# A graph and transformer kernel: a lighter first stretch, k/v sums beside the lookups, W_self in the edge loop, gathers into 36 row slots

## The chip, the cores and the metric

The kernel runs on one core of one Trainium2 chip. The metric is the device time of one execution in microseconds, as the median of several runs. One further execution was recorded by the profiler; every duration of a single instruction below comes from it.

## What is computed

Nodes x are 6250 x 256 and there are 100,000 edges sorted by destination. After a layer norm of x (xn), three parts follow:

```python
# graph attention: z = xn W_func^T, h_s = xn W_self^T
e = leaky_relu(a_src . z[src] + a_dst . z[dst] + a_edge . edge_attr)
alpha = softmax of e over the edges of one destination
gnn = relu(h_s + sum(alpha * z[src])) (+ xn)
# linear attention over all nodes, per head of 32
q = phi(xn Wq + bq); k = phi(xn Wk + bk); v = xn Wv + bv    # phi(t) = max(t, 0) + min(exp(t), 1)
kv = k^T v; ks = sum k; att = (q kv) / (q ks + 1e-6)
mix = LN(y + relu(y W1 + b1) W2 + b2), y = LN(xn + att Wo + bo)
# mixture of 6 experts, 2 for each node, on the normalised sum of both
```

## The kernel before, in words

Nodes are worked on in 25 groups of 250 (GROUPS, two blocks of R = 125 rows), since 6250 has no factor 128. An edge tile holds 125 edges; 450 steps (STEPS) of two tiles each cover all edges and blocks, 18 steps for each of the 25 turns of the edge loop (ZS = 18, HS = 3 parts of CS = 6 steps, QS = 75 parts in all). The order on each engine is the order of the code; semaphores hold the engines together. SyncE (SP) issues all plain DMAs from one queue, GpSimd (POOL) the indirect ones.

1. **First stretch**, one loop over the 25 groups. SyncE's `pass1` loads x, stores xn_rows, loads two chunks of edge features `attr_s` (125 x 1024 each), stores the columns xnT_d (128 x 500) and the scores s1_d, s2_d. VectorE (DVE) does statistics and norm (`p1_statistics`, `p1_norm`), TensorE (PE) transposes and then multiplies for scores, k and v (`products`), ScalarE (ACT) copies and does the exp, VectorE builds phi(k) (`p1_kv`, `p1_min`, `p1_phi`), TensorE sums k^T v in PSUM (`kv_sum`). GpSimd multiplies the edge chunks by awe (L559, and an add at L566 for one of them), VectorE reduces them to the edge sums ew_n (`p1_edges`, L1361). Then ew_n is stored to ew_d.
2. **Lookup stage**, 25 turns of three lookups. The scores of each edge's ends are found with one-hots: SyncE loads `lr_bc` (750 KB, the same for all 128 partitions), VectorE's `one_hots` (L1468) compares 3000 bf16 elements, TensorE multiplies the one-hots with the scores (48 small matmuls a lookup), GpSimd's `away` (L584) subtracts high parts, VectorE's `select` (L1450 to L1460) picks and adds. `self_part` on TensorE does xn W_self in the same loop, `self_copy` on ScalarE copies it, SyncE stores it to self_rows.
3. **Softmax**. GpSimd first gathers the edge sums from ew_d (L595), then begins with the row gathers of stage 4. VectorE scans 75 x 1500 scores.
4. **Edge loop**, 25 turns of 18 steps, together with the attention and feed-forward part of one group. For each step GpSimd gathers two tiles of 125 rows of xn_rows by index (L605, L621, L645), VectorE makes two weighted one-hots (L1658), TensorE multiplies (`step`), VectorE adds the block to acc (L1670). Gathered rows lie in `ring` (12 row slots, one for each tile of a part) and, for the first turns, in `ring0`, 36 slots of the memory `wexp`; from the fourth turn on `wexp` holds the expert weights, which SyncE loads at that turn. The gathers of part q wait in the ring for the steps of part q-1.
5. **Groups, router, experts**. SyncE's `rows_in` loads self_rows, xn_rows and mix_rows of a group; GpSimd and VectorE build the sum, TensorE routes, rows are sorted by expert, 65 tiles go through the experts, and rows are gathered back. Of the last turn of the edge loop, VectorE's `m_last` writes the last mix_rows, and VectorE waits for that store before stage 5.

## Time and profile before

| what | value |
|---|---|
| median of 3 runs | 2783.02 us (2782.51 to 2783.15) |
| profiled execution | 2780.47 us |
| its span, first to last instruction | 2778.4 us |
| granted TensorE clock, mean | 0.827 |
| busy: PE, DVE, ACT, POOL | 2029.3, 1635.5, 415.9, 1701.4 us |
| DMA moved | 384.95 MB, mean 139 GB/s |
| indirect gathers of rows, L645 | 792, mean 1240 ns, 4.3 us to landing |

The busy times are sums over stages with different limits, so they say little by themselves; the rows below take the stages one by one. Times in rows are microseconds from the span's start. Behind a row of the timeline, in brackets, is how long the engine had been idle and what ended that. A granted clock of 1.0 stands for 2.4 GHz and 0.5 for 1.2 GHz; means lie between.

### The profile page before, as it was taken

The numbers are of one execution on the slowest core, as the hardware profiler recorded it, in microseconds if no ns is written. First come the engines' busy times: TensorE is split into PE (matmuls) and PEld (weight loads), VectorE is DVE, ScalarE is ACT, GpSimd is POOL, SyncE is SP. The second block draws the span as 40 slices with busy tenths as digits, with TensorE's granted clock in tenths as the row PEclk, the third lists the DMA queues.
The fourth block names the chain that finished last, engine by engine and source line by source line (L and its number), as shares of the span: only waits on it lengthen the run. The fifth ranks groups of instructions, "written<-read, shape, count | busy, mean of one in ns | idle before, by whom it ended". The sixth has DMA issues, their size and how long they took to land.

```text
span 2778.4 us, 39696 instructions
## 1 busy us (share of the span) xinstructions
PE 2029.3 (73%) x11033; PEld 1584.9 (57%) x11033; DVE 1635.5 (59%) x3955; ACT 415.9 (15%) x1034; POOL 1701.4 (61%) x1328
## 2 busy tenths in 40 slices
PE   4666667775577777877788778777876555999993
PEld 1222256664466655655566566656654444888882
DVE  3555588899576656665666566566644545225353
ACT  1111100000111011101110111011101111433330
POOL 3444443336886888888888888888884074606064
PEclk8777767776798978888888888888887776999996
DMA  5333357774346444444444444444442243536363
GB/s 162 138 142 140 141 198 252 252 250 129 103 123 176 130 115 127 131 119 115 131 127 119 115 129 129 119 116 123 131 118 95 85 142 96 155 92 182 112 186 95
DMA packets 309598, 384.95 MB, mean 139 GB/s; under 512 B 112453, under 2 KB 259616, under 8 KB 309535
## 3 DMA queue, kind: packets, MB, share of 16 engines
q1 hardware_dynamic: 167966, 240.51, 26.2%
q0 software_dynamic: 141568, 143.66, 20.9%
q8 instruction: 32, 0.52, 0.1%
q14 instruction: 32, 0.25, 0.0%
HBM read 298.09 MB, written 84.76 MB: 138 GB/s over the span
## 4 chain that ended last, share of the span: by engine, by line
PE 28%; issue 22%; POOL 16%; DVE 15%; DMA 13%; DVEq 3%; ACT 1%; SPq 1%; POOLq 0%; ACTq 0%
PE bank L696 27%; POOL ring L645 7%; DMA ring<-xn_rows,idx_slot 7%; DMA work<-xn_rows 5%; POOL acc L559 2%; POOL wexp L605 2%; DVEq L1490 2%; DVE work L1450 2%; DVE a_s L1458 2%; POOL wexp L621 1%; POOL acc L566 1%; DVE onehot L1658 1%; SPq L327 1%; PE bank L1029 1%; POOL g_all L683 1%
## 5 line engine op out<-in xcount | busy, mean ns | idle before, releaser
L645 POOL DMA_INDIRECT ring<-xn_rows,idx_slot x792 | 982.1, 1240 | 257.1 <-issue 217.9
L696 PE MATMUL bank<-ring,onehot 125*125 125x257 f32 x1632 | 517.9, 459 | 277.5 <-DVE acc L1670 122.1
L696 PEld LDWEIGHTS bank<-ring,onehot 125*125 125x125 f32 x1632 | 344.4, 223 | 419.1 <-DVE onehot L1658 182.4
L1670 DVE TENSOR_TENSOR acc<-bank,acc 125x257 f32 x450 | 190.7, 424 | 413.4 <-PE bank L696 333.6
L1658 DVE TENSOR_SCALAR onehot<-iota_r,a_rel,a_hi 125x125 f32<-125x125 f32 x900 | 283.4, 378 | 0.0
L683 POOL DMA_INDIRECT g_all<-y_d,work x100 | 127.8, 1278 | 228.0 <-DMA y_d<-g_all 124.1
L696 PE MATMUL bank<-g_all 128*128 128x256 f32 x1040 | 237.8, 382 | 8.9 <-DVE g_all L1902 4.3
L559 POOL TENSOR_TENSOR acc<-acc,awe 125x1024 f32<-125x1024 f32 x50 | 117.3, 2346 | 164.5 <-DMA acc<-in_attr 161.9
L696 PEld LDWEIGHTS bank<-g_all 128*128 128x128 f32 x1040 | 193.5, 191 | 35.1 <-issue 6.3
L584 POOL TENSOR_TENSOR work<-iota_h,a_hi 125x588 f32<-125x588 f32 x75 | 103.0, 1375 | 177.6 <-DVE a_u L1460 176.6
L673 POOL DMA_INDIRECT sorted_d<-acc,work x100 | 121.5, 1215 | 127.7 <-issue 70.1
L696 PE MATMUL bank<-work,w_s 128*128 128x250 f32 x800 | 188.9, 379 | 0.9 <-ACT work L1135 0.8
L696 PE MATMUL bank<-w_s,work 128*125 128x256 f32 x800 | 184.1, 384 | 0.0
L696 PE MATMUL bank<-s_p,wexp 128*128 128x49 bf16 (+1 forms) x3600 | 121.7, 188 | 73.6 <-DVE wexp L1468 73.3
L696 PEld LDWEIGHTS bank<-w_s,work 128*125 128x125 f32 x800 | 153.4, 192 | 24.7
L696 PEld LDWEIGHTS bank<-work,w_s 128*128 128x128 f32 x800 | 154.7, 194 | 21.7 <-ACT work L1135 1.0
L696 PEld LDWEIGHTS bank<-s_p,wexp 128*128 128x128 bf16 (+1 forms) x3600 | 117.9, 103 | 85.1 <-issue 71.6
L696 PE MATMUL bank<-work 128*125 128x512 f32 (+2 forms) x404 | 154.3, 542 | 11.1 <-DVE work L1323 5.7
L1883 DVE TENSOR_TENSOR g_all<-bank,g_all 128x512 f32<-128x512 f32 x65 | 44.8, 690 | 190.1 <-PE bank L696 190.1
L1142 ACT ACTIVATE work<-bank,b_c 128x250 f32<-128x250 f32 x200 | 91.5, 470 | 412.8 <-PE bank L696 412.4
L696 PEld LDWEIGHTS bank<-work 128*125 128x125 f32 (+2 forms) x404 | 77.8, 231 | 103.0 <-issue 90.5
L696 PE MATMUL bank<-work,u_s 128*2 128x250 f32 x100 | 45.5, 609 | 114.7 <-ACT work L1096 114.7
(262 smaller groups left out, 3080.4 us busy)
## 6 DMA issues: line engine op xcount, KB each, us to landing
wexp<-lr_d SPq DMA_DIRECT2D x75, 750.0 KB, 5.1
acc<-in_attr SPq DMA_DIRECT2D x50, 500.0 KB
g_all<-sorted_d SPq DMA_DIRECT2D x65, 256.0 KB, 3.9
y_d<-g_all SPq DMA_DIRECT2D x65, 256.0 KB, 2.9
ring<-xn_rows,idx_slot POOLq DMA_INDIRECT x792, 4.3
work<-xnT_d SPq DMA_DIRECT2D x50, 250.0 KB, 5.3
work<-xn_rows SPq DMA_DIRECT2D x50, 250.0 KB
sorted_d<-spare SPq DMA_DIRECT2D x48, 256.0 KB, 7.2
```

The costliest lines, as they stand in the source:

```text
L559: ins = pool.tensor_tensor(attr_s[:, h], attr_s[:, h], awe[:, None, :].to_broadcast([R, CHUNK, ED]), ALU.mult)
L584: pool.tensor_tensor(away[:, h, :].rearrange("p (j n) -> p j n", n=HIS), iota_h[:, None, :].to_broadcast([R, JS, HIS]), a_hi[:, bass.ds(p, ...
L605: pool.indirect_dma_start(ring0[:, q * JS + j, 0:D], None, xn_rows, bass.IndirectOffsetOnAxis(ap=a_src[:, q, j:j + 1], axis=0)).then_inc(s ...
L645: pool.indirect_dma_start(ring[:, 2 * c + k, 0:D], None, xn_rows, bass.IndirectOffsetOnAxis(ap=idx_slot[:, h, 2 * c + k:2 * c + k + 1], ax ...
L673: pool.indirect_dma_start(sorted_d[p], bass.IndirectOffsetOnAxis(ap=rt_i[:, b, k:k + 1], axis=0), accv[:, b, 0:D], None).then_inc(s(f"sent ...
L683: pool.indirect_dma_start(o_in[b % 4][:, k], None, y_d[p], bass.IndirectOffsetOnAxis(ap=rt_i[:, b, k:k + 1], axis=0)).then_inc(s(f"rows_in ...
L696: return pe.matmul(o, l, r, start=first, stop=last_, **kw)
L1142: act.activation(m_h[:, f], bank[5 + h][:, 0:GROUP], ACT.Relu, bias=b1_c[:, f:f + 1]).then_inc(s("m_hread"), 1)
L1450: own.did(v.scalar_tensor_tensor(sel[:, a * CS:(a + 1) * CS, :], away[:, h, a * CS * HIS:(a + 1) * CS * HIS].rearrange("p (j n) -> p j n", ...
L1458: own.did(v.tensor_reduce(a_s[:, 0, :], sel, AX.X, ALU.add))
L1658: v.tensor_scalar(onehot[:, 2 * (z % CS) + k, :], iota_r[:], at(a_rel), at(a_p), ALU.is_equal, ALU.mult).then_inc(s("onehot"), 1)
L1670: v.tensor_tensor(to, bank[3 + z % 2][0:R, 0:D + 1], to, ALU.add).then_inc(s("summed"), 1)
```

## The change

- In the first stretch the k and v work is gone, and only one edge chunk per group is left. x is loaded into six buffers and normalised in place (`n_x`), the columns and scores have two buffers each. The loops of SyncE, GpSimd, VectorE and ScalarE are written out.
- In the lookup stage, `kv_part` and `kv_sum` stand on TensorE (with the bias as a matmul of one row), `kv_parts` on ScalarE, `kv_phi` on VectorE, and the other 25 edge chunks: `attr_times` on GpSimd behind three `away`, `p1_edges` on VectorE behind three selects. The store of ew_d comes at the end of the stage; W_self is gone from it.
- In the edge loop, TensorE does `self_part(i + 1)` behind `attention(i + 1)`, ScalarE `self_copy(i + 1)` behind `m_queries(i + 1)`.
- All 900 row gathers are written out by `step_rows`, into 36 slots (18 steps) of `wexp`, with one semaphore for three steps. The expert weights are loaded when step 450 is done.

```diff
-            def pass1(g, more):
-                sp.wait_ge(s("normed"), g + 1)
-                if more:
-                    load("p1_x", p_x, rows_of(x, g + 1))
-                load("p1_xn_out", rows_of(xn_rows, g), p_xn)
-                for h in range(2):
-                    freed(sp, s(f"attr_used{h}"), g)
-                    load(f"half_in{h}", attr_s[:, h], attr_v[bass.ds(g * 2 + h, 1)].rearrange("c p k f -> (c p) k f"))
...
+            for g in range(LN):
+                x_in(g)
...
+            for g in range(GROUPS):
                 sp.wait_ge(s("normed"), g + 1)
+                load(f"rows_out{g % LN}", rows_of(xn_rows, g), n_x[g % LN])
+                if g > 1:
+                    columns_out(g - 2)
+                    if g - 2 + LN < GROUPS:
+                        x_in(g - 2 + LN)
+                if g > 2:
+                    scores_out(g - 3)
+                if 2 <= g < GROUPS:
+                    attr_in(g)
...
+            for i in range(QS // HS):
+                body_with_attr(i)
+            sp.wait_ge(s("attr_used"), HALVES)
+            load("ew_out", ew_d.rearrange("t e -> (t e)").rearrange("(p k) -> p k", p=R), ew_n)
...
+            sp.wait_ge(s("stepped"), STEPS)
+            for l, t in enumerate((ew1, ew2, ew3)):
+                for e in range(EXPERTS):
+                    load("wexp_in", wexpv[:, l, e], cols(t[e]))
             mix_out(GROUPS - 1)
...
+            def step_rows(n):
+                z = n % ZS
+                freed(pool, s("stepped"), n - ZS + 1)
+                for k in range(2):
+                    j = 2 * (n % CS) + k
+                    pool.indirect_dma_start(ring[:, 2 * z + k, 0:D], None, xn_rows,
+                                            bass.IndirectOffsetOnAxis(ap=a_src[:, n // CS, j:j + 1], axis=0)
+                                            ).then_inc(s(f"rows_in{z // 3}"), 16)
...
+            def kv_part(g, j):
+                pe.wait_ge(s("k_in"), 16 * (g + 1))
+                freed(pe, s("p1_v"), 2 * g + j)
+                mm(bank[0][0:R, :], ones_row[:, 0:R], bkv_r[:], True, False)
+                for c in range(2):
+                    last = mm(bank[0][0:R, :], xnT_in[:, c, j * R:(j + 1) * R], wkv_s[:, c, :], False, c == 1)
+                last.then_inc(s("p1_kv"), 1)
+            def kv_sum(g, j):
+                pe.wait_ge(s("p1_phi"), 2 * g + j + 1)
+                pe.wait_ge(s("p1_v"), 2 * g + j + 1)
...
+            def kv_phi(g):
+                for j in range(2):
+                    v.wait_ge(s("p1_exp"), 4 * g + 2 * j + 2)
+                    v.scalar_tensor_tensor(p_phi[:, j], p_exp[:, j], 1.0, p_phi[:, j], ALU.min, ALU.add).then_inc(s("p1_phi"), 1)
...
-            repeated(v, QS // HS - 1, body)
-            body(QS // HS - 1, False)
+            for i in range(QS // HS):
+                body(i, i + 1 < QS // HS)
+                p1_edges(GROUPS + i)
+                kv_phi(i)
```

SyncE's queue in the loop of the first stretch, before (ISA and register rows set addresses and waits of the loop; the whole loop stands here):

```order
33 L327 DMA work<-in_x 125x2x256
34 L327 ISA
35 L327 DMA xn_rows<-work 125x2x256
36 L327 ISA
37 L327 DMA acc<-in_attr 125x1024
38 L327 ISA
39 L327 DMA acc<-in_attr 125x1024
40 L327 DMA xnT_d<-work 128x500
41 L327 ISA
42 L327 DMA s_d<-work 1x250 x2
```

and one group of the same place now:

```order
45 L326 DMA xn_rows<-work 125x2x256
46 L326 DMA xnT_d<-work 128x500
47 L326 DMA work<-in_x 125x2x256
48 L326 DMA s_d<-work 1x250 x2
49 L326 DMA acc<-in_attr 125x1024
```

One of two edge chunks left the group; the columns stored are those of two groups back, and the x loaded is that of four groups ahead.

VectorE in the lookup stage, from one one-hot (L1468) to the next but one, before:

```order
125 L1468 TENSOR_SCALAR wexp<-wexp,iota_p 128x3000
126 L1446 REGISTER_ALU
127 L1450 SCALAR_TENSOR_TENSOR work<-work,bank 125x294 x2
128 L1455 TENSOR_REDUCE a_s<-bank 125x12
129 L72 REGISTER_ALU
130 L1458 TENSOR_REDUCE a_s<-work 125x12
131 L72 REGISTER_ALU
132 L1460 ISA
133 L1460 TENSOR_TENSOR a_u<-a_s 125x12
134 L81 REGISTER_ALU
135 L1468 TENSOR_SCALAR wexp<-wexp,iota_p 128x3000
```

and now, at the turn from one group to the next (L1408 is the one-hot, L1320 the reduce of an edge chunk, L1428 `kv_phi`):

```order
210 L1408 TENSOR_SCALAR wexp<-wexp,iota_p 128x3000
211 L1390 SCALAR_TENSOR_TENSOR work<-work,bank 125x294 x2
212 L1395 TENSOR_REDUCE a_s<-bank 125x12
213 L1398 TENSOR_REDUCE a_s<-work 125x12
214 L1400 TENSOR_TENSOR a_u<-a_s 125x12
215 L1320 TENSOR_REDUCE acc<-acc 125x16
216 L1428 SCALAR_TENSOR_TENSOR work<-work 125x256 x2
217 L1408 TENSOR_SCALAR wexp<-wexp,iota_p 128x3000
```

Three instructions came in between the third select of a group and the next one-hot, and the register instructions left.

TensorE in the loop of the lookup stage, now, from the turn of the loop to the first lookup (before, the four matmuls of `self_part`, 125x256, stood behind the first lookup and nothing ahead of it):

```order
68 L680 MATMUL bank<-bkv_r,ones_row 125x512
69 L680 MATMUL bank<-work 125x512 x2
70 L756 ISA
71 L680 MATMUL bank<-work 128x129 x2
72 L770 ISA
73 L85 REGISTER_ALU
74 L680 MATMUL bank<-s_p,wexp 128x49 x36
```

The k/v part of this group and the sum of the group before (row 71, which waits for `kv_phi`) now stand ahead of the first lookup; the same five matmuls stand ahead of the second.

## Rows read from the trace of the kernel before

**Rows 1.** Windows by stage: length, busy time and count per engine, granted clock, DMA share, GB/s.

```profile
60.00:340.00 280.00, 178.73 (x528) 82.42 (x528) 157.55 (x374) 43.41 (x132) 133.27 (x67) 0.77 0.36 141
385.00:655.00 270.00, 198.73 (x3769) 173.51 (x3765) 241.66 (x442) 14.94 (x25) 101.11 (x74) 0.76 0.74 251
662.00:2089.00 1427.00, 1082.75 (x4120) 851.04 (x4121) 877.32 (x2198) 158.14 (x399) 1136.85 (x903) 0.84 0.47 123
```

**Rows 2.** Windows, two short slices inside a cycle of the first stretch.

```profile
204.00:206.00 2.00, 2.00 (x5) 0.66 (x3) 1.74 (x3) 0.37 (x1) 0.11 (x1) 0.50 0.34 123
207.00:207.50 0.50, 0.50 (x1) 0.02 (x1) 0.50 (x3) 0.20 (x1) 0.00 (x0) 0.50 1.03 403
```

**Rows 3.** Timeline of the first stretch (start, length), then a group of matmuls, 60 to 340.

```profile
197.81 2.35 POOL L559 TENSOR_TENSOR acc<-acc,awe 125x1024 f32<-125x1024 f32 x1 [6.38 <-DMA acc<-in_attr]
...
202.63 3.31 SPq L327 DMA_DIRECT2D acc<-in_attr  x2
...
204.26 1.22 DVE L1361 TENSOR_REDUCE acc<-acc 125x1024 f32 x1 [1.80 <-POOL acc L559]
...
206.70 0.76 DVE L1323 SCALAR_TENSOR_TENSOR work<-work 125x256 f32<-125x256 f32 x2
...
210.47 2.35 POOL L559 TENSOR_TENSOR acc<-acc,awe 125x1024 f32<-125x1024 f32 x1 [6.37 <-DMA acc<-in_attr]
...
L696 PE MATMUL bank<-work 128*125 128x512 f32 (+1 forms) x352 | 130.9, 531 | 0.0
```

**Rows 4.** Timeline of VectorE's one-hots in one cycle of the lookup stage.

```profile
498.89 1.98 DVE L1468 TENSOR_SCALAR wexp<-wexp,iota_p 128x3000 bf16<-128x3000 bf16 x1 [0.18 <-issue]
...
502.78 1.00 DVE L1468 TENSOR_SCALAR wexp<-wexp,iota_p 128x3000 bf16<-128x3000 bf16 x1
...
506.18 1.73 DVE L1468 TENSOR_SCALAR wexp<-wexp,iota_p 128x3000 bf16<-128x3000 bf16 x1 [0.43 <-issue]
...
510.04 1.98 DVE L1468 TENSOR_SCALAR wexp<-wexp,iota_p 128x3000 bf16<-128x3000 bf16 x1 [0.18 <-PE bank L696]
```

**Rows 5.** Timeline of the same cycle: GpSimd's subtraction, TensorE's W_self and two lookups.

```profile
503.09 1.73 POOL L584 TENSOR_TENSOR work<-iota_h,a_hi 125x588 f32<-125x588 f32 x1 [3.02 <-DVE a_u L1460]
...
502.80 3.78 PE L696 MATMUL bank<-wself_s,work 128*125 128x256 f32 x8 [0.33 <-DMA work<-xnT_d]
...
506.37 3.57 PE L696 MATMUL bank<-s_p,wexp 128*128 128x49 bf16 x96
```

**Rows 6.** Timeline at the end of the first stretch and of the lookup stage.

```profile
356.33 0.26 SPq L327 DMA_DIRECT2D ew_d<-acc  x1
...
360.43 0.93 DVE L1391 CAST acc<-acc 75x1500 f32<-75x1500 int32 x1
...
363.05 0.97 POOL L574 DMA_INDIRECT acc<-s_d,tab_i  x1 [8.05 <-DMA ew_d<-acc]
...
653.11 0.95 POOL L595 DMA_INDIRECT acc<-ew_d,tab_i  x1 [0.18 <-issue]
...
657.72 0.17 DVE L1460 TENSOR_TENSOR a_u<-a_s 125x12 f32<-125x12 f32 x1
...
661.92 1.66 POOL L605 DMA_INDIRECT wexp<-xn_rows,a_src  x1 [0.30 <-POOL wexp L601]
```

**Rows 7.** Gathers: timeline row, source view of L645 with waits, the page's step group.

```profile
727.32 1.21 POOL L605 DMA_INDIRECT wexp<-xn_rows,a_src  x1 [0.30 <-issue]
...
L645 POOL DMA_INDIRECT ring<-xn_rows,idx_slot x792: 1207/1214/1726, 849.6 to 2087.3; - x198
...
  PE bank L696: 39.2, 77
...
L696 PE MATMUL bank<-ring,onehot 125*125 125x257 f32 x1632 | 517.9, 459 | 277.5 <-DVE acc L1670 122.1
```

**Rows 8.** Timeline of the expert weight loads; chain of work at the last mix_rows store.

```profile
875.16 10.38 SPq L327 DMA_DIRECT2D wexp<-in_ew  x18
...
2100.29 5.29 DMA mix_rows<-work
```

More of the change, by code:

```diff
@@ L44 @@
 CHUNK = 16
-BIG = 1e30
+HALVES = 2 * GROUPS
+LN = 6
+GIN = [(GROUPS + LN - 1 - k) // LN for k in range(LN)]
+TOUT = [(GROUPS + 1 - k) // 2 for k in range(2)]
 BIG = 1e30
@@ L390, in _ @@
+            columns_out(GROUPS - 1)
+            for g in range(GROUPS - 3, GROUPS):
+                scores_out(g)
+            for k in range(2):
+                sp.wait_ge(s(f"n_s_out{k}"), 32 * ((GROUPS + 1 - k) // 2))
             sp.wait_ge(s("consts"), CONSTS)
@@ L396, in _ @@
             sp.wait_ge(s("lr_out"), 16)
-            def self_out(i):
-                sp.wait_ge(s("l_self"), i + 1)
-                load("self_out", rows_of(self_rows, i), l_self)
-            sp.wait_ge(s("p1_xn_out"), 16 * GROUPS)
-            sp.wait_ge(s("p1_xnT_out"), 16 * GROUPS)
+            for k in range(2):
+                sp.wait_ge(s(f"tiles_out{k}"), 16 * ((GROUPS + 1 - k) // 2))
             def body(i):
@@ L424, in mix_in, with self_out @@
                 load("m_xn", xn_in, rows_of(xn_rows, g))
+            def self_out(g):
+                sp.wait_ge(s("l_self"), g + 1)
+                load("self_out", rows_of(self_rows, g), l_self)
             def mix_out(g):
@@ L764, in _ @@
+                last.then_inc(s("n_s_ps"), 1)
+            for i in range(GROUPS + 1):
+                if i < GROUPS:
+                    transposes(i)
+                if i:
+                    scores(i - 1)
+            pe.wait_ge(s("n_s"), GROUPS)
             for a, what in enumerate((src_f, rel_l, hi_l)):
```

458 lines of the change are left out of this document (186 added, 272 removed).

## Prediction

> **What bounds the kernel now.** I read the busy time by stage first, then single cycles of each stage, then the groups that wait. The kernel runs in stages, and each has its own limit [rows 1].
>
> In the first stretch (25 groups) no engine is over 64% busy, and the DMA engines are busy 36% of the time at 141 GB/s. Slices inside one cycle show why that is a limit all the same [rows 2]: the share stands at 0.34 with 123 GB/s, and only while the 128-partition store of xnT_d moves does it go to 1.03 and 403 GB/s. So transfers whose tile has 125 partitions run at about a third of what 16 engines give, one behind the other. The cycle is 12.66 us, from one multiply of the edge features to the same one a group later, and that multiply starts 7.8 us after SyncE issued its load [rows 3]. Bytes fit: x 256,000, xn_rows 256,000 and two edge chunks of 512,000 are 1.54 MB, 121 GB/s over 12.66 us. This stretch is bound by narrow DMAs.
>
> In the lookup stage VectorE is busy 242 of 270 us [rows 1]. Its cycle of three lookups is 11.15 us, from 498.89 to 510.04 [rows 4]. The one-hot over 3000 elements takes 1.00 us when it starts first, and 1.98 or 1.73 us when GpSimd's `away` subtraction holds it up; where the one-hot is first, the subtraction takes 1.73 us [rows 5]. VectorE is the bound, and TensorE has slack.
>
> In the edge loop GpSimd bounds: it is busy 1137 of 1427 us and the rest is the 0.30 us before each gather [rows 1, 7]. Only 39.2 us stand under waits for TensorE, in 77 waits, so 39.2 - 77 x 0.30 = 16 us are true waits [rows 7].
>
> **The change part by part.** The sum is made against the profiled execution, 2780.5 us (span 2778.4); the median of the runs is 2783.0, 2.5 above.
>
> (a) First stretch, minus. k/v products, their reductions and one of two edge chunks per group leave; x gets six buffers, xnT two. The engines had slack, so only the bytes count: a chunk of 512,000 bytes at 125 GB/s is 4.1 us, and 12.66 - 4.1 = 8.6 us per group. A second chain also sets a pace: norm(g), then SyncE's issues, the batch of 8.6 us, about 2 us until it is seen, the multiply 2.35, the reduce 1.22, statistics and norm about 2.2, then norm(g+2): 16.5 to 17.5 us for two groups, 8.3 to 8.8 each. I take 8.8. That is 25 x (12.66 - 8.8) = 96 us. Six x loads now stand ahead of the first weights: five more, 10 us, less 2 us for the k/v bias that no longer is spread over 125 rows, so the loop starts 8 us later; but 10 us of x loads are then done. Behind the last reduce the k/v tail and kvbd are gone (up to the row at 360.43 in [rows 6]), 4 us. Sum: -96 + 8 - 10 - 4 = -102, say **-103**. Bounds: -112 (pace 8.5) and -70 (10.1, if more of the chain is exposed).
>
> (b) Lookup stage, plus. Each cycle gains on VectorE the reduce of one chunk, 1.22 us [rows 3] and 0.05 gap, and the two scalar_tensor_tensor of kv_phi, 0.76 us [rows 3] with gaps 0.83. GpSimd gets the multiply of 2.35 us behind the third subtraction; a one-hot that comes upon it waits between 0 and 2.35 us. I take 0.90, near the 0.98 that it now waits behind a subtraction. The loop registers go (the idle 0.43 us at the turn [rows 4]): -0.43. So 11.15 + 1.27 + 0.83 + 0.90 - 0.43 = 13.7 us, 25 x 2.57 = **+64**. Bounds: if VectorE always is first, 11.4 (+6); the other end is the rival below, 16.3 (+129).
> TensorE takes over much too. k/v products with kv_sum took 130.9 us in 22 groups, 5.95 each [rows 3]; two bias matmuls of the same width add about 2.6; W_self, 3.78 [rows 5], leaves. From 198.7 us in 270 [rows 1], 8.2 a cycle, it comes to about 13.0 of 13.7 at the mixed clock of now (0.76 granted). It fits, barely. ScalarE's six short reads per cycle are hidden: it is busy 15 of 270 us.
>
> (c) Between lookups and first gather, plus. Before, the first gather starts 4 us after the last lookup's add (657.7 to 661.9), since the edge sums lay in DRAM long ago [rows 6]. Now the last chunk's reduce ends 1.3 us after it, the store must land (ew_d issued 356.33, GpSimd goes on at 363.05: 6.7 us), and the six gathers of it take 8.8 us (653.11 to 661.92): 1.3 + 0.3 + 6.7 + 8.8 = 17.1, **+13**. Bounds +8 and +16.
>
> (d) The gathers, minus. 900 gathers at 1.21 + 0.30 us. The same 0.30 us stands before the unrolled ones (L605) [rows 7], so unrolling takes nothing off a gather. What 36 row slots take off are the 16 us of waits: **-16**. Bounds: -20, and 0 if TensorE falls behind. W_self's eight passes and the stall of ScalarE's queue behind self_copy cost TensorE 3 to 4 us a group, which the wait for rows covers: it is busy 1083 of 1427 us, 43 of 57 a group. Without that cover they would cost 25 x 3.5 = 88 us. The first step no longer waits for all 36 early gathers; GpSimd sets the end, so that gives nothing.
>
> (e) The last three steps now wait on one semaphore. A step takes four records of 459 ns pipelined, 517.9 x 4 / 1632 = 1.27 us [rows 7], two more are **+2.5**.
>
> (f) Expert weights. Rows live in `wexp`, so 18 loads move behind step 450. In the loop nobody waited for them. Their issue took 10.38 us [rows 8]; SyncE has the last mix_rows store behind them, which started at 2100.29 and took 5.29 to land [rows 8], and VectorE and GpSimd wait for it. 18 x 262,144 bytes at the 320 to 400 GB/s of wide transfers are 12 to 15 us. They can start when the last step is done, about 2094 (the last gather started at 2087.3 [rows 7], about 4 us to land, 2 for the step), the store lands near 2112 instead of 2105.6: **+6**. Bounds +3 and +14. The group loads that follow on the path (self_rows, xn_rows, mix_rows) are narrow and move with it.
>
> Moved off the path: idx_slot copies (0.2 us, VectorE has slack), self_rows stores (one narrow DMA a group in a loop at 0.47 share), two wself subtractions.
>
> Sum: -103 + 64 + 13 - 16 + 2.5 + 6 = -33.5. 2780.5 - 33.5 = 2747, as a median 2749.5; I say **2750 us**.
>
> **A rule weighed against the rows.** In [rows 5] a two-operand subtraction of GpSimd and a one-hot of VectorE never run together. The Trainium skill (SBUF - State Buffer, "SBUF: two separate sides") says that GpSimd and VectorE take the shared port pair as an exclusive lock for a whole instruction, and that a VectorE instruction with two SBUF inputs needs it as well, against a GpSimd one that reads SBUF. My sum has kv_phi, which has two SBUF inputs, run unhindered at 0.76 us. By that rule it too can wait behind the 2.35 us multiply. No row here shows a two-input instruction of VectorE beside a multiply of GpSimd.
>
> **Rivals.**
> 1. Lookups bound by a chain through TensorE (slower than before). kv_phi waits until GpSimd has done its subtraction and the multiply, as one-hots are seen to do [rows 4, 5]; kv_sum(i-1, 0) stands in TensorE's queue ahead of the lookup matmuls, and select waits for those. With the first kv_phi done about 4.1 us behind the last select (subtraction 1.2, being 1.73 less the 0.55 that it was held up, multiply 2.35, 0.4 for itself, gaps), and all matmuls at 1.2 GHz (a lookup half of 3.57 us, 1.78 [rows 5]; 512 columns in the two passes that the record count shows, 0.85, so a k/v part 2.56 and a kv_sum 0.43), selects start at 6.6, 11.4 and 14.3, and the cycle is 16.3 us: 25 x 5.15 = 129. Total 2780.5 - 103 + 129 + 13 - 16 + 8.5 = 2812, median 2814. It decides from a cycle of 15.05 us (97.5 / 25 = 3.9 more than now). For it: the clock stands at half in much of a cycle, and 13.0 us of TensorE in 13.7. Against: more work in a row is what came before the higher clock in this stage. Chance 0.14.
> 2. The unrolled VectorE wins nearly every race for the port: cycle 11.4 to 12.5, the stage costs +6 to +34. With +20: about 2706. For it: of the one-hots those that start without the 0.18 or 0.43 us of loop registers take 1.00 [rows 4]. Chance 0.20.
> 3. The first stretch keeps a pace of 10 us or more (the two-chunk chain exposed), -70: about 2783, no change. Chance 0.06.
> 4. Unrolled gathers lose the 0.30 us: 900 x 0.30 = 270 us less, about 2480. Against it the L605 row; 0.01.
> My own case, cycle 13 to 14.6: 0.59, from 2725 to 2774.
>
> **How the numbers follow.** Less than 0.2% (5.6 us) can't be told from no change. Faster: my case 0.59, rivals 2 and 4 with 0.21, so 0.80. Same: rival 3, 0.06. Slower: rival 1, 0.14. The range reaches below to rival 2 and above into rival 1: 2705 to 2790.
>
> **What the changed profile would show.** (a) the share of the DMA engines stays near 0.34 in the first stretch, the multiply comes every 8.6 to 9 us, and the lookups start about 100 us earlier. (b) from one-hot to the same one-hot 13 to 14.6 us; a TensorE idle before lookups whose releaser is VectorE's L1428 speaks for rival 1. (c) 17 us from the last lookup to the first gather. (d) gathers every 1.52 us with hardly a wait for TensorE. (f) the last mix_rows store lands some 18 us behind the last step. The prediction is wrong if the lookup cycle lies outside 13 to 14.6, or the edge loop has waits for TensorE.

## The result, and the profile after

| what | before | changed |
|---|---|---|
| median, on the same chip | 2782.8 us | 2810.5 us (2795.6 to 2816.5, 4 runs) |
| ratio, with its 95% interval | 1 | 1.0092 (1.0050 to 1.0135) |
| profiled execution, its span | 2780.5, 2778.4 us | 2795.6, 2793.8 us |

The changed kernel is slower, by 0.9%; the forecast was 2750, faster. The profiled execution is the shortest of its four, so the accounts below explain 15 us of a difference of 28. The same stages in the windows of the changed kernel, beside [rows 1]:

```profile
60.00:265.00 205.00, 62.67 (x175) 22.41 (x173) 62.20 (x165) 24.70 (x85) 45.97 (x23) 1.00 0.41 137
290.00:655.00 365.00, 331.19 (x3986) 199.32 (x3986) 253.03 (x505) 45.94 (x147) 171.41 (x97) 0.83 0.67 202
684.00:2092.00 1408.00, 1074.06 (x4314) 869.39 (x4314) 874.10 (x2123) 169.62 (x424) 1133.86 (x905) 0.87 0.47 126
```

The fault is in the second row: TensorE, which had slack ([rows 1], 199 of 270 us), is busy 331 of 365 us, and VectorE, which the forecast took for the bound, only 253.

The two profiled executions, cut at the first one-hot, the last lookup's add, the first gather and the last gather, in us:

| piece | before | changed | difference | forecast |
|---|---|---|---|---|
| up to the first one-hot | 382.4 | 287.9 | -94.5 | -103 |
| lookup stage | 275.5 | 378.9 | +103.4 | +64 |
| last lookup to first gather | 4.0 | 17.7 | +13.7 | +13 |
| gathers | 1426.6 | 1408.5 | -18.1 | -16 |
| after the last gather | 689.9 | 700.8 | +10.9 | +8.5 |

Four of five terms came as forecast, within 9 us. The lookup stage took 39 us more: its cycle is 15.2 us (378.9 / 25), outside the 13 to 14.6 that the prediction had named as its own test.

The timeline of the changed kernel in that stage, one turn of its cycle (start, length; idle before and its releaser in brackets):

```profile
514.06 1.21 DVE L1320 TENSOR_REDUCE acc<-acc 125x16 f32<-125x1024 f32 x1
515.19 0.83 DVE L1428 SCALAR_TENSOR_TENSOR work<-work 125x256 f32<-125x256 f32 x2
...
515.74 0.71 PE L680 MATMUL bank<-work 125*128 125x129 f32 x4 [1.45 <-DVE work L1428]
...
516.29 1.47 PE L680 MATMUL bank<-s_p,wexp 128*128 128x49 bf16 x48
...
517.68 1.86 PE L680 MATMUL bank<-bkv_r,ones_row 1*125 1x512 f32 x2
...
519.48 4.64 PE L680 MATMUL bank<-work 128*125 128x512 f32 x8
```

VectorE reduces the edge chunk (L1320) and makes phi of k (kv_phi, L1428). Only then does TensorE go on: kv_sum stands ahead of the lookups in its queue. The lookups of h=0 follow at 516.29, then the second k/v part with its bias row, and `select` waits for the lookups behind that. Who waits for whom, 290 to 655 us, from the view of waits (in total, times, longest):

```profile
DVE work L1390 <- PE bank L680: 106.6, 46, 5.6
PEld bank L680 <- DVE work L1428: 45.4, 24, 2.6
...
PE bank L680 <- DVE work L1428: 23.6, 18, 1.8
```

VectorE waits for TensorE and TensorE for VectorE in the same cycle. The prediction had said what such waits under L1428 would speak for: its first rival. What TensorE does in the stage, by form (busy, mean ns | idle before), 288 to 667 us:

```profile
L680 PE MATMUL bank<-work 128*125 128x512 f32 x200 | 137.2, 822 | 0.0
L680 PE MATMUL bank<-s_p,wexp 128*128 128x49 bf16 x2700 | 88.2, 189 | 0.6
L680 PE MATMUL bank<-bkv_r,ones_row 1*125 1x512 f32 x100 | 68.3, 767 | 9.4 <-issue 9.1 <-DMA work<-xnT_d 0.3
L680 PE MATMUL bank<-work 125*128 125x129 f32 x192 | 39.0, 336 | 23.7 <-DVE work L1428 23.6
```

The bias, one row of one partition, costs as much as either of the two products of 128 partitions in a part (137.2 us for both): 50 parts at 1.37 us. By the windows TensorE is busy 342 us of this stage, 13.7 us a cycle (the busy times of the single forms overlap and add up to more), and VectorE 261 us, 10.4 a cycle.

In the first stretch the multiply comes every 9.1 us here, and every 9.3 on average from 102.90 to 168.07 us (forecast 8.8), as the timeline shows, beside [rows 3]:

```profile
158.96 2.00 POOL L574 TENSOR_TENSOR acc<-acc,awe 125x1024 f32<-125x1024 f32 x1 [7.74 <-DMA acc<-in_attr]
...
168.07 2.00 POOL L574 TENSOR_TENSOR acc<-acc,awe 125x1024 f32<-125x1024 f32 x1 [7.12 <-DMA acc<-in_attr]
```

The end of the lookups and the start of the gathers, beside [rows 6], from the timeline: the edge sums are stored at 667.90, GpSimd fetches them from 675.11, and the first gather starts at 684.49.

```profile
666.57 0.17 DVE L1400 TENSOR_TENSOR a_u<-a_s 125x12 f32<-125x12 f32 x1
...
667.90 0.27 SPq L326 DMA_DIRECT2D ew_d<-acc  x1
...
675.11 1.52 POOL L605 DMA_INDIRECT acc<-ew_d,tab_i  x1 [21.00 <-DMA ew_d<-acc]
...
684.49 1.23 POOL L621 DMA_INDIRECT wexp<-xn_rows,a_src  x1 [0.30 <-POOL wexp L612]
```

The gathers by source, with what ended the idle time before them, beside [rows 7]. The 0.30 us stays ahead of each unrolled gather; of the 13.4 us under TensorE only 13.4 - 44 x 0.30 = 0.2 is a true wait.

```profile
L621 POOL DMA_INDIRECT wexp<-xn_rows,a_src x900: 1207/1214/4349, 684.5 to 2091.8; - x180
its engine sat idle before it (us, times) until:
  issue: 260.1, 854
  PE bank L680: 13.4, 44
```

The chain of work at the last mix_rows store, beside [rows 8]: it starts 20.7 us behind the last gather's start, where it was 13.0, and lands in 7.04 us, not 5.29, so 9.4 us later in all (forecast 8.5).

```profile
2112.47 7.04 DMA mix_rows<-work
```

### The profile page after: what moved, and what is told of

Its sections match the earlier page's. It is cut to its first block, busy times and chain, and to the rows that moved or that the text cites. A ratio compares the mean times of both kernels' runs of the same rounds, so it can differ in the third digit from the quotient of the medians.

```text
span 2793.8 us, 37168 instructions
## 1 busy us (share of the span) xinstructions
PE 2026.4 (73%) x11133; PEld 1564.8 (56%) x11133; DVE 1545.8 (55%) x3733; ACT 439.1 (16%) x1134; POOL 1669.9 (60%) x1302
## 4 chain that ended last, share of the span: by engine, by line
PE 29%; DMA 13%; issue 11%; DVE 7%; POOL 7%; SPq 4%; DVEq 1%; ACT 1%; ACTq 0%; POOLq 0%
PE bank L680 28%; DMA self_rows<-l_self 6%; POOL wexp L621 5%; SPq L326 4%; DMA work<-xn_rows 4%; DMA wexp<-xn_rows,a_src 2%; PE bank L1004 1%; DVE onehot L1618 1%; POOL g_all L667 1%; DVEq L1449 1%; DVE work L1694 1%; DVE acc L1630 1%; DVE work L1457 0%; DVE work L1459 0%; DVE st L1265 0%
## 5 line engine op out<-in xcount | busy, mean ns | idle before, releaser
L621 POOL DMA_INDIRECT wexp<-xn_rows,a_src x900 | 1127.6, 1253 | 274.1 <-issue 260.1
L680 PE MATMUL bank<-wexp,onehot 125*125 125x257 f32 x1800 | 530.6, 448 | 236.8 <-DVE acc L1630 145.6
L680 PEld LDWEIGHTS bank<-wexp,onehot 125*125 125x125 f32 x1800 | 387.2, 224 | 359.4 <-issue 252.4
L680 PE MATMUL bank<-work,w_s 128*128 128x250 f32 x800 | 211.8, 412 | 70.9 <-ACT work L1111 55.5
L680 PE MATMUL bank<-g_all 128*128 128x256 f32 x1040 | 239.4, 383 | 12.4 <-issue 8.0
L594 POOL TENSOR_TENSOR work<-iota_h,a_hi 125x588 f32<-125x588 f32 x75 | 120.5, 1608 | 165.5 <-DVE a_u L1400 163.2
L680 PE MATMUL bank<-work 128*125 128x512 f32 (+2 forms) x404 | 174.9, 582 | 36.2 <-DVE work L1428 28.1
L1320 DVE TENSOR_REDUCE acc<-acc 125x16 f32<-125x1024 f32 x50 | 60.8, 1215 | 158.2 <-POOL acc L574 158.2
L703 PE MATMUL bank<-ident,work 125*128 125x125 f32 x100 | 27.4, 428 | 158.5 <-DVE work L1287 158.5
L1390 DVE SCALAR_TENSOR_TENSOR work<-work,bank 125x294 f32<-125x294 f32 x150 | 62.2, 456 | 112.3 <-PE bank L680 111.8
L680 PE MATMUL bank<-wexp,g_all 128*128 x520 | 122.8, 379 | 0.4 <-issue 0.4
```

Source lines behind the costliest of these rows:

```text
L594: pool.tensor_tensor(away[:, h, :].rearrange("p (j n) -> p j n", n=HIS), iota_h[:, None, :].to_broadcast([R, JS, HIS]), a_hi[:, p:p + 1, : ...
L621: pool.indirect_dma_start(ring[:, 2 * z + k, 0:D], None, xn_rows, bass.IndirectOffsetOnAxis(ap=a_src[:, n // CS, j:j + 1], axis=0)).then_i ...
L680: return pe.matmul(o, l, r, start=first, stop=last_, **kw)
L1320: v.tensor_reduce(ew_n[:, c * CHUNK:(c + 1) * CHUNK], attr_s[:, c % 2], AX.X, ALU.add).then_inc(s("attr_used"), 1)
L1390: own.did(v.scalar_tensor_tensor(sel[:, a * CS:(a + 1) * CS, :], away[:, h, a * CS * HIS:(a + 1) * CS * HIS].rearrange("p (j n) -> p j n", ...
```

## The experiments

Three theories of the lookup stage. **C**: a chain through both engines (kv_phi, kv_sum, lookups, `select`), which is the place of my first rival. **T**: the sheer amount of TensorE's work. **P**: VectorE's work and its waits for the port that it shares with GpSimd, as in my sum. Edits are on the changed kernel unless said otherwise. Times are medians, each beside the kernel before on the same chip; its median was 2776.5 for runs 1 to 4, 2774.4 for 5 to 8, 2772.8 for 9 to 12 and 2782.0 for 13 to 15. "Stage" is the profiled execution from the first one-hot to the last lookup's add.

### 1. The changed kernel again

> The changed kernel once more, to see what its runs do: four of them lay between 2795.6 and 2816.5 us, where the kernel before keeps within 1.2 us. Theory T (TensorE's own work bounds the lookup stage, and its clock is granted anew in every execution): the runs scatter again over 10 to 20 us, and an execution that is longer has its extra time in the lookup stage, at a lower granted clock there. Theory P (VectorE and the port that it shares with GpSimd bound the stage): the scatter lies in how the races fall out, with the clock the same. If the first four runs were chance, all lie within 2 us of one another.

2798.2 us (2788.5 to 2803.7), ratio 1.0082 (1.0064 to 1.0101); stage 374.2. The runs scatter over 15 us, but on this chip those of the kernel before do too (2770.9 to 2785.8). The scatter belongs to neither theory, and a longer execution was not one at a lower mean clock, as T had it: 2796.4 us went with 0.828, 2801.4 with 0.870. Its cause was not found; effects below about 8 us are not read from single profiles. The stage in the windows of this execution, for comparison below:

```profile
292.00:666.00 374.00, 338.29 (x4094) 203.15 (x4093) 264.88 (x523) 46.87 (x150) 172.70 (x97) 0.83 0.64 198
```

### 2. Another order on TensorE

```diff
                 for h in range(HS):
-                    if h < 2:
-                        kv_part(i, h)
-                        if not (isinstance(i, int) and i == 0):
-                            kv_sum(i - 1, h)
...
                     last.then_inc(s("lr_used"), 1)
+                    if h == 0 and not (isinstance(i, int) and i == 0):
+                        kv_sum(i - 1, 0)
+                        kv_sum(i - 1, 1)
+                    if h < 2:
+                        kv_part(i, h)
```

> On TensorE alone the order within a lookup cycle is changed: the lookup matmuls of h=0 come first, then both kv_sum of the group before, then kv_part(i,0), the lookups of h=1, kv_part(i,1), the lookups of h=2. The work is the same. Theory T (TensorE's work, busy 342 of 378 us of the stage, bounds it): only its 24 us of waits for kv_phi (L1428) and a part of the other gaps go, so 15 to 30 us less than the changed kernel, about 2785. Theory C (my rival 1: the chain kv_phi, kv_sum, lookups, select bounds it): the chain is cut, select finds its lookups ready and the cycle falls from 15.2 to VectorE's 13.3 or so, 40 to 50 us less, about 2765. Theory P (VectorE and the port): no change within 5 us.

2837.0 us, ratio 1.0215 (1.0197 to 1.0233); stage 416.7: no theory had it. The waits of this kernel, 310 to 610 us, where the changed one has 87.8, 0.2 and 19.0 for the same three:

```profile
DVE work L1391 <- PE bank L680: 57.9, 31, 4.7
DVE wexp L1409 <- DMA wexp<-lr_d: 50.5, 17, 4.3
...
PE bank L680 <- DVE work L1429: 31.3, 18, 2.1
```

kv_sum still had VectorE's kv_phi to wait for, now ahead of the lookups of h=1 and with a k/v part behind it, so the order had moved the chain and not cut it. And xnT's buffer came free later, so that SyncE's queue stood at that load, with the loads of lr_d behind it. Run 5 bears this out: with that load moved behind those of lr_d, VectorE's waits for lr_d are gone.

### 3. No bias

```diff
-                mm(bank[0][0:R, :], ones_row[:, 0:R], bkv_r[:], True, False)
```

> The one-partition matmul that adds the k/v bias is left out (b_k and b_v are zero in these inputs, so that the sum is the same). It is 98 records of 760 ns, 66.4 us of TensorE in the stage. Theory T: nearly all of it comes off, 45 to 66 us less than the changed kernel, about 2755, until VectorE's cycle of some 12.5 to 13.3 us is the limit. Theory C: the bias matmul stands in the chain ahead of the lookups of h=0 and h=1 but the wait for kv_phi stays and grows, 10 to 30 us less. Theory P: no change within 5 us.

I had written that the biases are zero; they are not, and this kernel leaves them out of k and v. 2755.2 us, ratio 0.9932 (0.9910 to 0.9955), 43 less than run 1; stage 333.8. P falls: nothing of VectorE's or GpSimd's work was touched. Of the others T (45 to 66) is nearer than C (10 to 30).

### 4. No k/v sums

> The k/v sums are left out altogether (kv_part and kv_sum on TensorE, their three reads on ScalarE, kv_phi on VectorE), so that linear attention gets zeros; the load of xnT stays. What is left in a lookup cycle is the lookups, the edge chunk and VectorE's 11.15 us. Theory T: TensorE falls to about 200 us and VectorE bounds the stage: cycle 11.15 + 1.27 - 0.43 and one wait for the port of 0 to 2 us, so 12.0 to 13.5, 25 x 2.4 = 40 to 80 us less than the changed kernel, about 2740. Theory C: the same 40 to 80. Theory P: only kv_phi's 0.83 and its waits go, 20 to 35 us less, about 2780.

```diff
-                        kv_part(i, h)
...
-                            kv_sum(i - 1, h)
...
-            repeated(act, GROUPS, kv_body)
...
-                kv_phi(i)
```

2747.8 us, ratio 0.9885 (0.9862 to 0.9908), 50 less; stage 322.2, 12.9 us a cycle. The whole stage in the windows of this kernel:

```profile
296.00:618.00 322.00, 149.24 (x3604) 141.84 (x3602) 245.93 (x475) 0.00 (x0) 164.03 (x97) 0.51 0.71 230
```

and a line of its waits, 310 to 610 us:

```profile
DVE wexp L1401 <- DMA wexp<-lr_d: 69.7, 20, 4.7
```

So 50 us is what the k/v sums cost beside the lookups. VectorE is the busiest here, but the cycle is no bare sum of its work: it now waits for the loads of lr_d. TensorE is at its lower clock, 1.2 GHz, nearly all the time.

### 5. The order of run 2, with SyncE's load of xnT moved

```diff
+            body(0)
+            for i in range(QS // HS):
                 attr_in(GROUPS + i)
...
+                if i + 1 < QS // HS:
+                    body(i + 1)
+                k_in(i)
```

> The TensorE order of the run before (lookups of h=0, both kv_sum, kv_part(i,0), lookups of h=1, kv_part(i,1), lookups of h=2), and SyncE's load of xnT (k_in) moved behind the next cycle's three loads of lr_d, so that it no longer holds them up. That run was 39 us slower than the changed kernel, with 50 us of VectorE's waits for wexp<-lr_d in 300 us, which the changed kernel doesn't have. If those waits come from SyncE's queue behind k_in, they vanish here, and theory T says what was to be seen there: the stage 15 to 30 us shorter than the changed kernel's 374 to 379, about 2780 in all. Theory C: 40 to 50 us shorter, about 2755. If the waits come from the bandwidth of the transfers instead, the time stays near 2837.

3012.2 us, ratio 1.0856 (1.0832 to 1.0881); stage 591.3. The load was put in the wrong place. Timeline of this kernel:

```profile
529.68 1.21 DVE L1323 TENSOR_REDUCE acc<-acc 125x16 f32<-125x1024 f32 x1
530.81 2.63 DVE L1431 SCALAR_TENSOR_TENSOR work<-work 125x256 f32<-125x256 f32 x2
530.98 2.18 POOL L576 TENSOR_TENSOR acc<-acc,awe 125x1024 f32<-125x1024 f32 x1
...
533.37 0.99 DVE L1411 TENSOR_SCALAR wexp<-wexp,iota_p 128x3000 bf16<-128x3000 bf16 x1
...
534.75 0.43 SPq L326 DMA_DIRECT2D work<-xnT_d  x1
...
539.43 2.06 PE L682 MATMUL bank<-bkv_r,ones_row 1*125 1x512 f32 x2 [4.70 <-DMA work<-xnT_d]
```

The third load of lr_d waits for the one-hot of h=2 (533.37), xnT's load stood behind it, and the k/v part and the lookups of h=1 waited for that: a ring through three engines and SyncE's queue, 23.6 us a cycle. The waits for lr_d are gone, as expected of the queue; nothing else can be read from this run.

### 6. The second edge chunk back in the first stretch

```diff
-                if 2 <= g < GROUPS:
-                    attr_in(g)
+                if g:
+                    attr_in(2 * g)
+                    attr_in(2 * g + 1)
...
-                attr_times(GROUPS + i)
...
-                p1_edges(GROUPS + i)
```

> The second edge chunk of each group goes back into the first stretch; k/v sums and unrolling stay beside the lookups. The stretch gets 25 loads of 512,000 bytes with 125 partitions more, at 125 GB/s 4.1 us each: its pace goes from 9.1 to about 13, plus 95 to 105 us. Theory T (TensorE's work bounds the lookups): the stage hardly moves, 0 to 20 us less, and the gap ahead of the gathers shrinks by nothing (the store still stands there): total 80 to 105 us more than the changed kernel, about 2890. Theory P (VectorE and the port bound it): the reduce (1.27) and the multiply's blocking (0.9) leave each cycle, 25 x 2.2 = 54 us less, total about 45 more, 2845.

2814.4 us, ratio 1.0131 (1.0105 to 1.0158), 13.6 us more than run 1 by the ratios. The first one-hot comes at 379.6, 88 us later; the stage takes 328.0, 46 less; and the gap ahead of the gathers is gone (21 us), which I had denied: the edge sums were stored long before. T had at most 20 us off the stage, and is not enough alone. Beside the lookups the chunk costs 67 us (46 + 21), three quarters of the 88 that moving it took off the first stretch.

### 7. The bias in bf16

```diff
-                mm(bank[0][0:R, :], ones_row[:, 0:R], bkv_r[:], True, False)
+                mm(bank[0][0:R, :], ones_b[:, 0:R], bkv_p[:], True, False)
...
+                for k in range(n):
+                    t.did(v.tensor_copy(bkv_p[r], bkv_r[r]))
+                    t.settle()
+                    t.did(v.tensor_tensor(bkv_r[r], bkv_r[r], bkv_p[r], ALU.subtract))
+                    t.settle()
+                v.tensor_copy(bkv_p[r], bkv_r[r]).then_inc(s("bias"), 1)
```

> The k/v bias is still added on TensorE, but as one bf16 matmul of 65 partitions in place of the f32 one of one partition: rows 0, 32 and 64 hold the three bf16 parts of the bias, the rest zeros, against a block of ones. The f32 one takes two passes, 1.33 us a part; a bf16 one of 512 columns takes one, 0.2 to 0.5 us. 50 parts save 40 to 55 us of TensorE. Theory T: 30 to 45 us less than the changed kernel (without any bias it was 43 less), about 2763, which is 13 below the kernel before. Theory C or P: within 10 us of the changed kernel.

2762.5 us, ratio 0.9957 (0.9936 to 0.9979), 35 less than run 1 by the ratios; stage 338.8. The bias in the groups by form of this kernel, one record a part where there were two:

```profile
L682 PE MATMUL bank<-bkv_p,ones_b 65*125 65x512 bf16 x50 | 27.0, 541 | 13.7 <-issue 8.2 <-DMA work<-xnT_d 5.5
```

68.3 us became 27.0. T had this (30 to 45 less); C, which had it within 10 us of the changed kernel, had not.

### 8. Narrow transfers cut in two

```diff
+            def load2(sem, dst_, src_):
+                load(sem, dst_[0:112], src_[0:112])
+                load(sem, dst_[112:R], src_[112:R])
...
-                load(f"attr_in{h}", attr_s[:, h], attr_v[c])
+                load2(f"attr_in{h}", attr_s[:, h], attr_v[c])
```

> Each transfer of x, xn_rows and edge features in the first stretch and of the edge features beside the lookups (tiles of 125 partitions) is cut into two, 112 and 13 partitions. Theory N (the first stretch is bound by narrow transfers, which use a third of the engines: share 0.33, 125 GB/s): the bytes of a group, 1.02 MB, then need 3 to 4 us instead of 8.2, and the pace falls from 9.1 us to between 4.5 and 6.5, where the chain of norm, multiply and reduce or SyncE's issues (eight instead of five a group) takes over: 65 to 110 us less than the changed kernel, about 2710. If the pace is set by the chain and not by the transfers, 0 to 30 us less; if a cut transfer runs no faster, no change or some us more for the issues. The lookup stage stays within 10 us by theory T.

2725.9 us, ratio 0.9834 (0.9810 to 0.9858), 69 less than run 1 by the ratios; the first one-hot at 232.4, where it was at 291.9. Two short windows of this kernel, in a burst of transfers and behind it, beside [rows 2]:

```profile
108.00:110.00 2.00, 0.01 (x1) 0.00 (x0) 0.00 (x0) 0.00 (x0) 0.95 (x1) 0.50 1.13 349
...
112.00:114.00 2.00, 0.00 (x0) 0.00 (x0) 1.82 (x6) 0.00 (x0) 0.74 (x1) 0.50 0.07 21
```

A burst goes at 349 GB/s where 125 rows together went at 123, and then the DMA engines lie nearly idle: over the six multiplies from 113.26 to 156.86 us the pace is 7.3 us a group. What sets it then was not tried. The lookup stage took 370.1 us, 4 less than in run 1.

### 9. kv_phi ahead of the last select

```diff
                 select(i, 1)
                 if more:
                     one_hots(i + 1, 1)
+                kv_phi(i)
                 select(i, 2)
...
                 p1_edges(GROUPS + i)
-                kv_phi(i)
```

> On VectorE alone kv_phi(i) moves from behind the reduce of the edge chunk to ahead of select(i,2); TensorE's order and every amount of work stay. In the changed kernel VectorE ends a cycle with select(i,2), the reduce (1.21 us) and kv_phi (0.83, or 2.63 where GpSimd's multiply holds the port), and TensorE, with kv_sum ahead of the lookups of h=0 and h=1, waits for it (24 to 42 us under L1428). Theory C (one chain through both engines: kv_phi, kv_sum, lookups, select): the reduce and the blocking leave the chain, 1.2 to 2.4 us a cycle, 30 to 60 us less than the changed kernel, about 2755. Theory T (TensorE's work alone, 340 us busy of 375): at most its idle time goes, 10 to 25 us less, about 2780. Theory P (the sum of VectorE's work and its waits for the port): within 5 us.

2748.2 us, ratio 0.9915 (0.9897 to 0.9932): 46 less than run 1 by the ratios, and faster than before. Waits, 292 to 616 us, and the windows of the stage:

```profile
DVE work L1390 <- PE bank L680: 42.0, 31, 5.6
...
PEld bank L680 <- DVE work L1429: 6.1, 16, 1.0
```

```profile
291.00:617.00 326.00, 307.40 (x4104) 197.20 (x4104) 278.16 (x529) 46.86 (x150) 175.19 (x97) 0.91 0.75 227
```

The same work in the same TensorE order, and the stage takes 326 us where it took 374 (run 1). Of the 48 us, 31 are TensorE's busy time (338.3 to 307.4) at a granted clock of 0.91 where it was 0.83, and 17 its idle time. C had this (30 to 60 less), T (10 to 25) and P (within 5) had not.

### 10. No multiply beside the lookups

```diff
-                attr_times(GROUPS + i)
+                pool.wait_ge(s(f"attr_in{(GROUPS + i) % 2}"), 16 * ((GROUPS + i) // 2 + 1))
+                pool.sem_inc(s("attr_mul"), 1)
```

> The multiply of the edge chunk beside the lookups (25 on GpSimd, 2.0 us each) is left out, so that the second half of the edge features is summed without its weights; its load and the reduce stay. With the whole chunk out of the stage the stage was 48 us shorter. Theory C: the part of this that is the multiply holding up kv_phi (0.83 becomes 2.63 us) and the reduce waiting for the product: 10 to 30 us less than the changed kernel. Theory T: 0 to 8 us less. Theory P with my 0.90 us of blocking a cycle: 22 less.

2798.0 us, ratio 1.0085 (1.0070 to 1.0099), no change; stage 377.3. C's 10 to 30 for the multiply and P's 22 are both wrong. There was little to take away: of the 25 kv_phi pairs of the changed kernel the multiply held up three (two in run 1), the others took 0.83 us or less.

### 11. The cut transfers in the kernel before

```diff
-                    load("p1_x", p_x, rows_of(x, g + 1))
-                load("p1_xn_out", rows_of(xn_rows, g), p_xn)
+                    load2("p1_x", p_x, rows_of(x, g + 1))
+                load2("p1_xn_out", rows_of(xn_rows, g), p_xn)
...
-                    load(f"half_in{h}", attr_s[:, h], attr_v[bass.ds(g * 2 + h, 1)].rearrange("c p k f -> (c p) k f"))
+                    load2(f"half_in{h}", attr_s[:, h], attr_v[bass.ds(g * 2 + h, 1)].rearrange("c p k f -> (c p) k f"))
```

> The cut of the 125-partition transfers into 112 and 13 partitions (72 us less in the changed kernel) in the kernel before: x, xn_rows and both edge chunks of the first stretch. Theory N (narrow transfers set its 12.66 us a group): 1.54 MB then take 4 to 5 us instead of 12.3, and VectorE, busy 8 us of a group, or the chain of load, norm and multiply is next, at 8.5 to 10.5 us: 25 x 2.2 to 4.2 = 55 to 105 us less than before, about 2695. If the first stretch's pace in the kernel before is the chain of its single buffers, 0 to 30 us less.

2734.8 us, ratio 0.9867 (0.9850 to 0.9883), 38 less than before, not 55 to 105. So narrow transfers were a part of its 12.66 us a group, and not all. What sets the first stretch then was not followed up.

### 12. Three edits together

The edits of runs 7, 8 and 9.

> The changed kernel with three edits together: kv_phi ahead of select(i,2), the k/v bias as one bf16 matmul, and the narrow transfers cut in two. Alone the second gave -35 and the third -72 against the changed kernel (2798). Theory C: the first and the second both shorten one chain, until VectorE's cycle of some 12.4 to 13 us is the limit (310 to 325 us, where it was 374): 50 to 65 less in the stage and 60 to 72 less in the first stretch, about 2670. Theory T: 35 to 45 and 72, about 2688. If the cut transfers were to speed the lookups' loads up too, some us more.

2661.4 us (2656.4 to 2662.8), ratio 0.9590 (0.9576 to 0.9604). The windows of its lookup stage:

```profile
234.00:533.00 299.00, 256.99 (x4054) 185.72 (x4054) 275.04 (x532) 46.87 (x150) 184.11 (x97) 0.90 0.72 247
```

The cycle is 11.9 us, under the 12.4 that I had set as VectorE's floor; the total is below both C's 2670 and T's 2688, and VectorE is again the busiest, 275 of 299.

### 13. The reduce ahead of the last select

```diff
+                p1_edges(GROUPS + i)
                 select(i, 2)
...
-                p1_edges(GROUPS + i)
                 kv_phi(i)
```

> On VectorE alone the reduce of the edge chunk moves ahead of select(i,2), and kv_phi stays the last of the cycle. Theory C: the chain from select(i,2) to kv_phi, kv_sum and the lookups loses the reduce's 1.21 us a cycle, 30 us in all, a little more by the higher clock that comes with shorter waits, a little less where the multiply is not ready in time: 20 to 40 us less than the changed kernel (2798), about 2768. Theory T (the amount of TensorE's work): within 5 us. If the chunk's 48 us were its transfer's bandwidth: within 5 us too.

2793.0 us, ratio 1.0038 (1.0021 to 1.0055): against the 1.0082 of run 1 some 12 us less; stage 365.1. T had within 5 us, C 20 to 40: the sign is C's, the size about half of it.

### 14. A third order on TensorE

```diff
+                    if h == 0:
+                        kv_part(i, 0)
+                    if h == 1 and not (isinstance(i, int) and i == 0):
+                        kv_sum(i - 1, 0)
+                        kv_sum(i - 1, 1)
+                    if h == 2:
+                        kv_part(i, 1)
...
+                third_in(i + 1, 0)
+                k_in(i)
+                third_in(i + 1, 1)
                 attr_in(GROUPS + i)
...
+                third_in(i + 1, 2)
```

> VectorE keeps the order of the changed kernel. TensorE takes the lookups of h=0, kv_part(i,0), the lookups of h=1, both kv_sum of the group before, the lookups of h=2, kv_part(i,1); SyncE loads lr_d for the next cycle one by one around xnT, each where its buffer comes free. In my first order kv_sum stood between the lookups of h=0 and h=1, so that the wait for kv_phi fell on select(i,1) with a k/v part behind it; here 5 us of work that waits for nothing stand ahead of kv_sum. Theory C: the chain is cut from this side, 30 to 55 us less than the changed kernel, about 2755. Theory T: 5 to 20 less. Against both: k/v part(i,1) is now the last of a cycle, and kv_phi(i) and the load of xnT(i+1) wait for it; if that closes a new chain, no gain or slower.

2786.1 us, ratio 1.0009 (0.9991 to 1.0027), 20 less than run 1 by the ratios; stage 355.3. That is the upper end of T's 5 to 20, and under C's 30 to 55. TensorE's waits for kv_phi are gone. In their place the timeline shows the clause that I had set against both, the wait for xnT, and kv_phi held up beside GpSimd's subtractions:

```profile
508.35 3.64 POOL L598 TENSOR_TENSOR work<-iota_h,a_hi 125x588 f32<-125x588 f32 x3
...
509.12 0.33 SPq L326 DMA_DIRECT2D work<-xnT_d  x1
...
509.55 2.72 DVE L1435 SCALAR_TENSOR_TENSOR work<-work 125x256 f32<-125x256 f32 x2
...
512.02 1.11 PE L684 MATMUL bank<-bkv_r,ones_row 1*125 1x512 f32 x2 [1.64 <-DMA work<-xnT_d]
```

### 15. kv_phi early, transfers cut, bias as it was

The edits of runs 8 and 9.

> The changed kernel with kv_phi ahead of select(i,2) and the narrow transfers cut in two, the bias as it was. Alone these gave -50 and -72 against 2798, and with the bf16 bias all three gave 2661. If they add up: 2676, range 2665 to 2690, and the change is then worth 45 to 70 us against the kernel before with the same cut (2735).

2695.4 us, ratio 0.9675 (0.9651 to 0.9700). As a ratio this is 90 us less than before, where run 9 gave 24 less than before and the cut 69: they add up (0.9675 of run 9's 2773 is 2683, inside the expected 2665 to 2690). Against the kernel before with the same cut (0.9867) the change with kv_phi early is worth 0.0192, 53 us; and as it stands, cut alone (0.9834), 0.0033, 9 us.

## Why the prediction was wrong

**The step that failed is the last of (b): "It fits, barely."** I had counted TensorE's work as 13.0 us a cycle and VectorE's, with its waits for the port, as 13.7, taken the larger, and let the two overlap without a wait between them. The changed kernel took 25 x 15.2: 13.7 in which TensorE is busy and 1.5 in which it waits. That the 13.7 of the forecast comes back is chance; it was VectorE's, and VectorE is busy 10.4. Three things stood in place of that step.
- *TensorE's work was mis-sized a little.* 13.7 us busy a cycle: products and sums 6.9 (172.0 us as one group) where I had 5.95, the bias 2.73 where I had 2.6, at a clock of 0.83.
- *Each engine waits for the other once a cycle, which a count of their work does not show.* kv_phi was the last of VectorE's cycle and kv_sum among the first of TensorE's. Moving two instructions of 0.4 us took 46 us off (run 9), more than the miss of 39. This is the place of my first rival, to which I gave 0.14.
- *Less work on either side shortened the stage too*: the bias in bf16 35, no k/v sums 50, the chunk 46 in the stage. That fits a coupled cycle, and it is what made T look right at runs 3, 4 and 7.

The rival's total of 2814, 4 us from the measured 2810, is luck. It had the stage at +129 where the profiled execution has +103, a cycle of 16.3 us for 15.2, and two parts of its working were wrong. One is the price of a k/v part, 2.56 us with all matmuls at 1.2 GHz: measured, bias and products take 4.1 (68.3 and 137.2 us over 50 parts) at a mixed clock. The other is the multiply. It does hold up kv_phi at times. In the timeline of the changed kernel the pair takes 2.64 us beside it, and 0.83 otherwise:

```profile
651.75 2.64 DVE L1428 SCALAR_TENSOR_TENSOR work<-work 125x256 f32<-125x256 f32 x2
651.92 2.18 POOL L574 TENSOR_TENSOR acc<-acc,awe 125x1024 f32<-125x1024 f32 x1
...
652.29 0.71 PE L680 MATMUL bank<-work 125*128 125x129 f32 x4 [1.42 <-DVE work L1428]
```

By the rule that the prediction weighed (the Trainium skill, SBUF - State Buffer, "SBUF: two separate sides") this was to be expected, and the trace agrees. But it costs the chain nothing: the next kv_sum waits for the first instruction of the pair only, and starts 0.54 us behind the pair's start here and 0.55 at 515.74, where nothing held it up. The second, which is the one held up, is not needed until the lookups of h=0 and a k/v part are through. In run 8 the multiply held up 24 of the 25 pairs, and the stage was 370.1 us, not longer than run 1's 374.2; with the multiply left out (run 10) nothing was gained. Of the chunk, the reduce ahead of kv_phi was worth 12 us (run 13). What makes up the rest of the chunk's 46 is open: its transfer of 125 partitions and its place in SyncE's queue were not taken away alone.

**What the clock did.** In runs with the same matmuls in the stage, the granted clock was the higher the less TensorE was idle, roughly: 0.69 (run 5), 0.78 (2), 0.82 (10), 0.83 (1, 8), 0.85 (13, 14), 0.88 (15), 0.90 (6), 0.91 (9). It is no strict order: run 14 was idle for 40 of 356 us at 0.85, run 10 for 32 of 377 at 0.82. The eight matmuls of a k/v part and a sum took 4.64 us at 519.48 in the changed kernel, at a granted clock of 0.50 (519 to 524 us), 3.7 us behind a wait of 1.45. The same eight, one turn earlier in the same kernel and at a granted clock of 1.00 (505 to 508 us), took

```profile
505.68 2.43 PE L680 MATMUL bank<-work 128*125 128x512 f32 x8
```

If the wait brought the clock down, it was paid twice, as idle time and as slower matmuls after it. That is argued from the order of events, not shown by a run of its own; in run 9 less waiting and a higher clock came together, and their shares (17 and 31 us) can't be told apart as causes.

**(a), right within 9 us**, and for the stated reason: cutting the narrow transfers (run 8) took 60 us off this stretch, and a burst went at 349 GB/s. The pace was 9.3 us where I had 8.8, some 12 us over the 25 groups; the other parts of the term came out about 4 us better. The Trainium skill (DMA: Bandwidth & Descriptors, "Why a DMA increments its semaphore by 16 and not by 1") says that a transfer is spread over the largest number up to 16 that divides its slowest dimension on both sides. By my working that is 5 for 125, 16 for 112 and 13 for 13; the shares of 0.34 and 1.13 agree.

**(c), right**: the store and six fetches, 13.7 us for 13. Run 6, where the sums are ready early, took them away again.

**(d), right**: the gathers keep 1.21 + 0.30 us unrolled, and the 16 us of true waits became 0.2. What ScalarE's and TensorE's waits in the loop cost is hidden, as forecast.

**(e) and (f), right as far as can be told**, 10.9 for 8.5: the last mix_rows store lands 9.4 us later behind the last gather, and the rest is inside the scatter of the stretch after the gathers, which was 692 to 708 us over the runs with the same code there.

**My own rivals**: of the second, VectorE wins nearly all races (one-hots at a median of 0.996 us), but that did not set the cycle. The 0.90 us of waiting for the port that my sum had is not there, and with VectorE busy 10.4 us a cycle my 13.7 for it was too high; TensorE hid that.

The median of the changed kernel lies 15 us above its profiled execution (2 in the kernel before). The 13 us between are in none of these terms; no profile of a longer execution of that very kernel on that chip exists.

## What to carry to other kernels

When work moves onto an engine with slack, don't only add up its busy time: write down what stands first and last in each engine's cycle, and who waits for whom across the turn. If the last instruction of one engine's cycle feeds the first of the other's, the cycle is longer than either engine's work (here 15.2 us for 13.7 and 10.4), and a cheap cure is to issue the producer earlier; here two instructions moved up turned 0.8% slower into 0.9% faster. Ask also which instruction of the producer the consumer waits for: a delay behind it is free. A bias row of one partition can be as dear as a product of 128 (1.37 us each here). And where transfers of 125 partitions bind, try cutting them into 112 and 13: it took 69 us off one kernel here and 38 off the other.

## What had not been expected of the hardware

- The same GpSimd multiply of 125 x 1024 took 2.35 us before and 2.00 us in the changed kernel (medians of 50; the shortest were 2.34 and 2.00). Its tile lies elsewhere now, but no run isolates that, so the cause is open.
- Cutting each transfer in two let a burst run nearly three times as fast (123 to 349 GB/s), for about 0.5 us more of SyncE's issuing (xn_rows: 0.81 us for 0.28).
- In the same stage TensorE's granted clock was 0.51 without the k/v sums (run 4, busy 149 of 322 us) and 0.91 with them (run 9, busy 307 of 326 us).
